# Window attention: the band mask moved from TensorE products into VectorE's row maximum

**Profile.** How to read it: one execution, slowest core, us unless ns; L and a number is a source line. 1 busy time by engine, 2 the same in 40 slices (tenths; PEclk the granted TensorE clock), 3 DMA queues, 4 the chain that set the end, 5 groups by cost and what they waited for, 6 DMA issues and landing times. The chain is left out here.

```text
span 1429.4 us, 24216 instructions
## 1 busy us (share of the span) xinstructions
PE 1144.2 (80%) x6166; PEld 802.4 (56%) x6167; DVE 853.0 (60%) x2033; ACT 409.0 (29%) x755; POOL 620.7 (43%) x798
## 2 busy tenths in 40 slices
PE   4888416899999998278889888888379999999960
PEld 3766204566666665145555555548376777777740
DVE  2656572888888887367777777744582222222217
ACT  1434102212222221024444444442103333333310
POOL 0555431665656665235445554540003444444420
PEclk8999667999999999669999999995559999999985
DMA  5566403101110100135565555512001111111129
GB/s 163 173 216 200 133 3 87 45 23 44 44 43 23 44 0 1 61 94 139 122 146 135 111 135 136 136 41 93 25 8 48 62 62 62 62 62 62 60 60 333
DMA packets 92149, 124.96 MB, mean 87 GB/s; under 512 B 12353, under 2 KB 73666, under 8 KB 92114
## 3 DMA queue, kind: packets, MB, share of 16 engines
q1 hardware_dynamic: 68434, 78.78, 20.8%
q0 software_dynamic: 14080, 32.92, 7.0%
q10 hardware_dynamic: 9600, 12.85, 3.0%
HBM read 86.32 MB, written 37.78 MB: 87 GB/s over the span
## 5 line engine op out<-in xcount | busy, mean ns | idle before, releaser
L1195 DVE TENSOR_REDUCE c_negmax<-c_ps_s 128x2 f32<-128x512 f32 x256 | 164.5, 683 | 53.5 <-PE c_ps_s L1291 53.2
L1801 PE MATMUL e_ps_h<-w,e_xT 128*128 x576 | 185.0, 465 | 1.5 <-ACT e_xT L1721 1.5
L1163 ACT ACTIVATE c_probs<-c_ps_t 128x1024 f32<-128x1024 f32 x128 | 131.0, 1023 | 127.7 <-PE c_ps_t L1303 127.7
L896 PE MATMUL f_ps_h<-guT,b_qT 128*128 128x352 f32 x512 | 163.8, 475 | 3.8 <-ACT b_qT L743 3.7
L1695 POOL DMA_INDIRECT e_x<-x3n,e_idx x72 | 69.8, 969 | 169.9 <-DVE e_idx L1761 165.0
L1316 PE MATMUL c_ps_o<-c_probs,c_va 128*32 128x256 f32 x1024 | 121.1, 385 | 17.9 <-POOL c_probs L1090 17.9
L1801 PEld LDWEIGHTS e_ps_h<-w,e_xT 128*128 128x128 f32 x576 | 104.8, 192 | 49.1 <-issue 4.0
L896 PEld LDWEIGHTS f_ps_h<-guT,b_qT 128*128 128x128 f32 x512 | 97.7, 196 | 58.5 <-issue 10.3
L1761 DVE COPY e_idx<-token 128x1 int32 (+1 forms) x72 | 11.0, 154 | 171.7 <-PE e_ps_x L1790 171.3
L907 PE MATMUL f_ps_d<-dnT,f_hqT 128*128 128x256 f32 (+1 forms) x384 | 97.1, 395 | 19.1 <-DVE x L814 17.2
L1818 PE MATMUL e_ps_y<-w,e_gT 128*128 (+1 forms) x432 | 105.5, 380 | 1.4 <-ACT e_gT L1728 1.4
(11 more groups left out here) (282 smaller groups left out, 2157.4 us busy)
## 6 DMA issues: line engine op xcount, KB each, us to landing
o_y<-expert_out SPq DMA_DIRECT2D x32, 256.0 KB, 4.8
k_parts<-a_kp POOLq DMA_DIRECT2D x16, 384.0 KB, 3.0
c_kst<-k_parts SPq DMA_DIRECT2D x32, 192.0 KB
q_parts<-c_qp SPq DMA_DIRECT2D x16, 384.0 KB, 9.5
c_qst<-q_parts SPq DMA_DIRECT2D x32, 192.0 KB
w<-in_L_ffn_w_dram ACTq DMA_DIRECT2D x8, 704.0 KB, 5.9
a_x<-in_x_dram SPq DMA_DIRECT2D x16, 256.0 KB, 3.9
a_ctx<-in_ctx_dram SPq DMA_DIRECT2D x16, 256.0 KB, 4.7
```

Of the source, the lines that this page charges most:

```text
L896: a = nc.tensor.matmul(ps_h[:, q, 0:HALF], qT[:, p, t, c], k.guT[:, c, q * HALF:(q + 1) * HALF], start=(c == 0), stop=(c == CH - 1))
L1163: nc.scalar.activation(probs[:, g % 4], ps_t[:].rearrange("p h (t s) -> p h t s", t=TT), ACT.Exp).then_inc(exp_done, 1)
L1195: nc.vector.tensor_reduce(negmax[:, h], ps_s[:, j].rearrange("p (t s) -> p t s", t=TT), X, ALU.max, negate=True).then_inc(max_done, 1)
L1801: m = nc.tensor.matmul(ps_h[:, p, q, 0:EF], xT[:, p, c], w1[:, bass.ds(off + (c * 2 * EF + q * EF), EF)], start=(c == 0), stop=(c == CH - 1))
```

**Timings so far.**

- median of 3 runs: 1433.38 us (1432.61 to 1437.59)
- profiled execution: 1431.03 us, span 1429.4 us, mean granted clock 0.893
- TensorE matmul busy: 1144.2 us (80%)
- TensorE weight load busy: 802.4 us (56%)
- VectorE busy: 853.0 us (60%)
- ScalarE busy: 409.0 us (29%)
- GpSimd busy: 620.7 us (43%)
- maxima (VectorE, L1195): x256, 164.5 us busy, 53.5 us idle before them
- mask products (TensorE, L1291): x256, 72.5 us busy, no idle before them

**Computes.**

```python
# 16 heads of 16 channels, S = 256, window w = 128: query i sees keys with |j - i| <= 128
scores = jnp.einsum('bhcid,bhcjd->bhcij', q_c, k_c)
band = jnp.abs(j - w - i) <= w
valid = band[None, :, :] & (key_pos >= 0) & (key_pos < S)
scores = jnp.where(valid[None, None], scores, big_neg)
probs = jax.nn.softmax(scores, axis=-1)
out = jnp.einsum('bhcij,bhcjd->bhcid', probs, v_c)
```

**Change tried.** The 256 mask products and the bf16 mask go. A float32 tile `band` of four 128-column blocks (zeros, late triangle, early triangle, zeros) replaces it. For each head VectorE runs two fused instructions in place of the one reduction, one for each query tile of 256 keys: it adds the band to the scores in PSUM, multiplies by -1, writes the block back over the scores, and gives out the minimum of it, starting from 1e30. VectorE also increments a new semaphore, which nothing waits for, after each wait for scores.

```diff
-                nc.gpsimd.affine_select(out=k.maskf[:, 0], in_=k.zeros[:], compare_op=ALU.is_ge, fill=-BIG, base=0,
+                nc.gpsimd.affine_select(out=k.band[:, 1], in_=k.zeros[:], compare_op=ALU.is_ge, fill=-BIG, base=0,
                                         pattern=[[-1, P]], channel_multiplier=1).then_inc(ids, 1)
-                nc.gpsimd.affine_select(out=k.maskf[:, 1], in_=k.zeros[:], compare_op=ALU.is_ge, fill=-BIG, base=0,
+                nc.gpsimd.affine_select(out=k.band[:, 2], in_=k.zeros[:], compare_op=ALU.is_ge, fill=-BIG, base=0,
                                         pattern=[[1, P]], channel_multiplier=-1).then_inc(ids, 1)
...
-                nc.gpsimd.tensor_copy(k.mask[:], k.maskf[:]).then_inc(ids, 1)
+                nc.gpsimd.memset(k.band[:].rearrange("p (t e) s -> p t e s", t=TT)[:, 0, 0], 0.0)
+                nc.gpsimd.memset(k.band[:, 3], 0.0).then_inc(ids, 1)
...
                     dve.wait_ge(s_done, HEADS * n + h + 1)
-                    nc.vector.tensor_reduce(negmax[:, h], ps_s[:, j].rearrange("p (t s) -> p t s", t=TT), X,
-                                            ALU.max, negate=True).then_inc(max_done, 1)
+                    dve.sem_inc(v_taken, 1)
+                    for t in range(TT):
+                        s = ps_s[:, j, t * S:(t + 1) * S]
+                        m = nc.vector.tensor_tensor_reduce(
+                            out=s, in0=s, in1=k.band[:, 2 * t:2 * t + 2].rearrange("p a s -> p (a s)"), scale=-1.0,
+                            scalar=BIG, op0=ALU.add, op1=ALU.min, accum_out=negmax[:, h, t:t + 1])
+                    m.then_inc(max_done, 1)
...
                     for t in range(TT):
-                        nc.tensor.matmul(ps_s[:, j, t * S:(t + 1) * S], qst[0:KS, p, h, t * P:(t + 1) * P],
-                                         kst[0:KS, p, h], start=(t == 0), stop=False, skip_group_check=True)
-                    m = nc.tensor.matmul(ps_s[:, j, P:P + S], k.identb[:], k.mask[:].rearrange("p a t -> p (a t)"),
-                                         start=False, stop=True, skip_group_check=True)
+                        m = nc.tensor.matmul(ps_s[:, j, t * S:(t + 1) * S], qst[0:KS, p, h, t * P:(t + 1) * P],
+                                         kst[0:KS, p, h], start=(t == 0), stop=(t == TT - 1), skip_group_check=True)
                     m.then_inc(s_done, 1)
...
-        k.maskf = sb("maskf", [P, 2, P])
-        k.mask = sb("mask", [P, 2, P], BF16)
+        k.band = sb("band", [P, 2 * TT, P])
```

More of the change, by code:

```diff
@@ L988, in stage_window_attention @@
         (ld_cv, rstd_ready, q_normed, q_turned, q_hi, q_rest, q_mid, q_split, q_stored, s_done, max_done,
-         st_done, exp_done, cut_done, pv_done, ot_out, to_done, o_read, x3_ready, va_ready, m_split, tm_done, tm_out, mw, consts) = (
+         st_done, exp_done, cut_done, pv_done, ot_out, to_done, o_read, x3_ready, va_ready, m_split, tm_done, tm_out, mw, consts, v_taken) = (
             sem("c_" + n) for n in (
@@ L992, in stage_window_attention @@
                 "st_done", "exp_done", "cut_done", "pv_done", "ot_out", "to_done", "o_read", "x3",
-                "va", "m_split", "tm_done", "tm_out", "mw", "consts"))
+                "va", "m_split", "tm_done", "tm_out", "mw", "consts", "v_taken"))
         stk = [[sem(f"c_stk{h}{p}") for p in range(2)] for h in range(2)]
```

**After the run.** Slower: a run takes 3.4% more time than it did.

The changed kernel took 1482.85 us (median of 4 runs, 1477.69 to 1488.69) against 1433.47 us: ratio 1.0339, interval 1.0301 to 1.0377, about 49 us slower. The profiled execution has a span of 1476.1 us, against 1429.4 us.

The account below looks back on a forecast made before the run. VectorE was taken to pace the window attention loop: 1.6 x 16 = 26 us more, plus some 4 us in the first maxima, 1433 + 30 = 1463 us. Predicted 1462 us, 8 times in 10 within 1438 to 1500 us.

Parts of the forecast that it names:

- VectorE becomes the engine that paces the loop: Window attention: VectorE needs 15.7 + 4.4 = 20.1 us a batch element; slower by over 0.5% has chance 0.80.
- The fused instruction at 480 ns, 0.96 us a head: VectorE's maxima: two instructions of 480 ns, 960 instead of 683 ns, 16 times 0.28 = 4.4 us a batch element.
- A batch element of 22.1 us after, 20.1 busy and 2 of waits: Window attention: VectorE's 20.1 us of work plus 2 us of remaining waits, 1.6 x 16 = 26 us more.
- the 20.50 us before: Window attention, kernel before: one batch element's time, between reciprocals starting at 760.58 and 781.08 us; 16 such elements.
- Some 4 us in the first maxima, which nothing overlaps: First maxima of the window attention: some 4 us more in all, overlapped by nothing.
- TensorE gets back 1.8 us an element: Window attention: 16 mask products removed per batch element, 0.11 us each, about 1.8 us of TensorE's time.
- The other side, faster because VectorE's waits swallow 2.5 us of extra work an element: Window attention: fused instruction 420 ns, 4.8 us of waits absorb 2.5, TensorE saves 1 us: 1417 us; faster, chance 0.12.
- The sum, 30 us: Whole kernel: 26 us from 16 batch elements plus some 4 us in the first maxima, 1433 + 30 = 1463 us.

**Why the prediction was right on the direction and half wrong on the cause.**

The changed kernel took 1482.85 us; 1462 us was predicted, with a range of 1438 to 1500 us. The main cause of the result is one that was not foreseen: VectorE's loop grew from 163 to 291 instructions a pass, and at each of the five jumps back VectorE stood still for 5.1 to 5.8 us and then 2.6 to 3.0 us while its instructions were loaded again. With the loop of the changed kernel written out, all else the same, it took 1449.46 us: 33.4 of the 49 us were that. The kernel before, lengthened to 291 by semaphore increments alone, went from 1432.33 to 1474.94 us with two such stops at each jump, and lengthened to 227 it took only 5.7 us more and had no stop. The remaining 16 us are VectorE's longer maxima. The Trainium skill, "Runtime: NRT & Kernel Launch", section "Instruction fetch mechanics", warns of this: a taken branch whose target isn't in the window held forces a load before the engine goes on. The traces agree, with 5 loads a pass and the two stops; the same section speaks of blocks of 16 KiB and 512 instructions held, where here VectorE's loads are 8 KB each and a pass of 291 instructions was not held. In that they differ, and the measurement decides.

Point by point:

- **VectorE becomes the engine that paces the loop, so the kernel is slower: right in the main.** With VectorE's loop written out, the fused instructions cost 18.7 us over the kernel before when the mask products are kept, and 16.3 us over the kernel before written out as well when they are gone. In that last pair TensorE's weight loads for scores waited 35.6 us in 200 for the maxima in place of 6.3. VectorE still waited 18.7 us of them for scores, so the two engines share the pace. What of the fused instruction costs the time (the second source, the write back, or two instructions with a read each in place of one) was not separated.
- **The fused instruction at 480 ns, 0.96 us a head: too dear.** In an unbroken row they start 0.38 us apart, four in a pair of heads and a last read of 0.14 us: 1.67 us a pair where the two reductions took 1.28. That is at most 0.39 x 8 = 3.1 us more a batch element and not 4.4, since the next instruction can start together with the last read; VectorE's busy time rose by 2.8. The nearest rows used, of 419 and 481 ns, were durations of instructions by themselves, and a duration isn't the distance between starts.
- **A batch element of 22.1 us after, 20.1 busy and 2 of waits: met by luck, and from a base too short.** With the loop written out the elements took 22.3 us on average, of which VectorE was busy 19.1 and idle 3.2 (171.2 us busy in 200): the busy time was put too high and the waits too low. The step that failed was the 20.50 us before: elements alternate between about 20.4 and 22.2, and the one that was read was a short one. The average before was 21.3, so the rise is 1 us and not 1.6, 16 us for the stage and not 26.
- **Some 4 us in the first maxima, which nothing overlaps: too much.** From the first head's maximum to the start of the last of these 16 heads it took 12.4 us before and 14.0 us after, 1.6 us more.
- **TensorE gets back 1.8 us an element:** this was not counted as a gain in the forecast, rightly. Removed alone, the 256 products gave 3.2 us in all; TensorE's weight loads then waited longer for the maxima.
- **The other side, faster because VectorE's waits swallow 2.5 us of extra work an element: it came by half.** VectorE's extra was only a little above that, 2.8 us. Its waits ahead of the maxima did fall, with the loop written out in both kernels, from 34.1 to 19.9 us in 200, thus from about 3.6 to 2.2 us an element: 1.4 us were swallowed and the rest lengthened the element. The waits that are left are for TensorE's scores.
- **The sum, 30 us:** of what it names 16 us were real, and it lacks the 33 us of the stops, for which it has no term. The number was within its range because two errors went against each other, and that is no credit to the sum.

What stays open is why a stop is as long as it is. A load itself takes 0.3 to 0.8 us at these stops; the one at the stop from 846.51 to 852.16 us begins at 849.7. In that stretch the 16 DMA engines were 97% busy with stacks of keys and queries and expert weights:

```profile
846.00:853.00 7.00, 2.86 (x22) 1.49 (x22) 1.27 (x8) 2.96 (x3) 0.92 (x3) 1.00 0.97 213
```

(Windows view of the changed kernel: PE, PEld, DVE, ACT, POOL busy; granted clock; DMA share; GB/s.) That the load waits behind them was not tried, and it can't be the whole cause. In the second stop of the same pass the DMA engines were 27% busy; its load ran from 855.3 to 855.7 us, and VectorE went on only at 857.24:

```profile
854.27:857.24 2.97, 2.76 (x13) 2.09 (x12) 0.00 (x1) 0.10 (x1) 2.30 (x5) 0.53 0.27 93
```

Two more things were not tried. All passes of 291 begin at the same place of VectorE's code, so whether the place counts beside the length isn't known. And of the 128 instructions that the change adds to a pass, 32 are increments of a semaphore that nothing waits for; whether a pass of 259 without them would have been held isn't known either.

**What to carry to other kernels.**

Count the instructions of a loop's body on each engine before splitting one instruction into several: here a pass of 227 ran without a stop, and one of 291 cost 6.7 us at each jump back, more than the added work itself. In a trace, look for long idle times with "issue" as what ended them, right after a jump back, and for a line of instruction loads in the DMA view of a stretch well inside the loop; a loop written out is the test, and the same edit on the kernel before its control. Price an added instruction by the distance between starts in an unbroken row, and read the base from several turns of a loop and not from one.

**What the runs showed of the hardware beyond that.**

TensorE's clock fell too. In the kernel before it was granted in full (2.4 GHz) from 632 to 963 us; in the changed one each of the five double stops, in which TensorE also stood idle, came with one stretch of 3.4 to 13.7 us at half (1.2 GHz), and the kernel before with 291 instructions a pass shows the same, 3.4 to 10.2 us each time, so that in the changed kernel 780 to 820 us shows 0.83:

```profile
780.00:820.00 40.00, 31.15 (x210) 14.99 (x210) 29.19 (x133) 14.69 (x17) 14.11 (x32) 0.83 0.47 104
```

The same stretch of the changed kernel with the loop written out was at full clock (1.00); it had two stretches of 3.4 and 6.8 us at half later on, and so had the kernel before with only the mask products left out. A fall thus needs no stop of VectorE; with the products kept and no stops there was none. How much of the 33.4 us the clock is was not measured by itself; an element after a stopped one took 22.3 to 22.7 us, hardly more than the 22.3 us without stops, so little of it reaches that far.
